# A deformable convolution's strips with four column groups, fills inside the strips, and clips of row distances on GpSimd

## What was changed

- The groups of taps become four and five. A contraction of four taps uses the four column groups once; of the fifth tap each column group does a quarter of the strip's rows. `add_strip` adds four partial sums in place of three.
- Only strip 0 is packed (by VectorE) and filled ahead; GpSimd packs the other seven, and the two fills of strip s + 1 take slots of the three mixing banks after the two halves of strip s, copied out by VectorE.
- In each half of a strip, the row distances of the first set (two taps) are clipped by GpSimd, `min(d, 1) - 1`, in place of ScalarE's `relu(1 - d)`; the sign goes into `conv_rep`, which GpSimd multiplies by -1 for those taps.
- Two of the sixteen writes of the normalised image move to GpSimd, and the split of the second half of the positions moves from ahead of strip 0 to the end of strip 1.

```diff
-GROUP_TAPS = (5, 4)
-SETS = (((0, 1), (2, 3), (4,)), ((0, 1), (2, 3)))
+GROUP_TAPS = (4, 5)
+SETS = (((0, 1), (2, 3)), ((0, 1), (2, 3), (4,)))
 MIX_DEPTH = 3
+ON_POOL = ((0, 0), (1, 0))
+BY_SCALAR = tuple(len(SETS[half]) - 1 for half in range(2))
...
-        packed = arena[:, 0:STRIPS * VPITCH * BANDS].rearrange("p (s x b) -> p s x b", s=STRIPS, b=BANDS)
+        n_a, n_b = (STRIP_BLOCKS * PATCH * k for k in GROUP_TAPS)
+        row_set = VPITCH * BANDS
+        packed = [arena[:, n_a + n_b + row_set * k:n_a + n_b + row_set * (k + 1)] for k in range(3)] \
+            + [hat_x_odd[:, row_set * k:row_set * (k + 1)] for k in range(2)] \
+            + [flat_quads[:, VPIX + 4 * BLK + row_set * k:VPIX + 4 * BLK + row_set * (k + 1)] for k in range(2)] \
+            + [work[:, n_b:n_b + row_set]]
+        packed = [a.rearrange("p (x b) -> p x b", b=BANDS) for a in packed]
...
-        hats_v = [work[:, 0:n_a], scratch[:, 0:n_b]]
+        hats_v = [scratch[:, 0:n_a], work[:, 0:n_b]]
...
-        REACH_SLOTS = {"turned": 2 * STRIP_BLOCKS, "spread": 3 * STRIP_BLOCKS + 1}
+        ORDER = []
+        for s in range(STRIPS):
+            ORDER += [("mix", s, 0, b) for b in range(STRIP_BLOCKS)]
+            ORDER += [("reach", "spread")] * (s == 1) + [("fill", 2 * s + 2)] * (s + 1 < STRIPS)
+            ORDER += [("mix", s, 1, b) for b in range(STRIP_BLOCKS)]
+            ORDER += [("reach", "turned")] * (s == 0) + [("fill", 2 * s + 3)] * (s + 1 < STRIPS)
+        SLOT = {what: n for n, what in enumerate(ORDER)}
...
-        U_BANK, V_BANK, SUM_BANK, MIX_BANKS, FILL_AT = 0, 2, 4, (5, 6, 7), (1, 2, 3, 5, 6, 7)
+        U_BANK, V_BANK, SUM_BANK, MIX_BANKS, FILL_AT = 0, 2, 4, (5, 6, 7), (2, 3)
...
-        QUADS_ON_SCALAR = ((0, 2), (1, 2), (2, 2), (3, 2), (0, 3), (1, 3))
-        QUADS_ON_VECTOR = ((0, 0), (0, 1), (1, 0), (1, 1), (2, 0), (2, 1), (3, 0), (3, 1), (2, 3), (3, 3))
+        QUADS_ON_SCALAR = ((0, 2), (1, 2), (2, 2), (3, 2), (0, 3))
+        QUADS_ON_VECTOR = ((0, 0), (0, 1), (1, 0), (1, 1), (2, 0), (2, 1), (1, 3), (3, 0), (3, 1))
+        QUADS_ON_POOL = ((2, 3), (3, 3))
...
+
+            pool.wait_ge(norm_ready, NORM_2 + 1)
+            for r, q in QUADS_ON_POOL:
+                const(quarter_write(pool.tensor_scalar, q, r), last_rows[r // 2])
+            for r in range(QUARTERS):
+                pool.wait_ge(quarters_ready[r], 3)
+            for k in range(2):
+                pool.wait_ge(last_rows[k], 2)
+            for s in range(1, STRIPS):
+                const(pack_patches(pool.tensor_copy, s), packed_up)
+
+            pool.wait_ge(conv_rep_loaded, 64)
+            for half, i in ON_POOL:
+                taps = conv_rep[:, GROUP_TAPS[0] * half + SETS[half][i][0]:GROUP_TAPS[0] * half + SETS[half][i][-1] + 1, :]
+                const(pool.tensor_scalar(taps, taps, -1.0, None, ALU.mult), consts_made)
+
+            for s in range(STRIPS):
+                for half, i in ON_POOL:
+                    pool.wait_ge(dist_v, sets_through(s, half - 1) + i + 1)
+                    down = hats_v[half][:, :, SETS[half][i][0]:SETS[half][i][-1] + 1, :]
+                    pool.tensor_scalar(down, down, 1.0, 1.0, ALU.min, ALU.subtract).then_inc(hat_vp, 1)
 
             def store_quads():
 
...
-            def pack():
-
-                for r in range(QUARTERS):
-                    v.wait_ge(quarters_ready[r], 3)
-                v.wait_ge(last_rows, QUARTERS)
-                for s in range(STRIPS // 2):
-                    pack_patches(v.tensor_copy, s).then_inc(packed_up[0], 1)
+            def pack_first():
+
+                v.wait_ge(quarters_ready[0], 3)
+                v.wait_ge(quarters_ready[1], 3)
+                v.wait_ge(last_rows[0], 2)
+                pack_patches(v.tensor_copy, 0).then_inc(first_packed, 1)
...
-                    v.wait_ge(hat_v, sets_through(s, half))
+                    v.wait_ge(hat_v, sum(BY_SCALAR) * s + sum(BY_SCALAR[0:half + 1]))
+                    v.wait_ge(hat_vp, 2 * s + half + 1)
...
-                for i in range(3):
+                for i in range(QUARTERS):
                     ins = v.scalar_tensor_tensor(x_own[rows, here], psum[QUARTER[i], SUM_BANK, :], near_flag[QUARTER[i], :], x_own[rows, here],
                                                  ALU.mult, ALU.add)
-                    if i < 2:
+                    if i + 1 < QUARTERS:
                         step(ins)
                 ins.then_inc(strips_added, 1)
 
+            def copy_fill(f):
+
+                at = SLOT["fill", f]
+                v.wait_ge(mixed, at + 1)
+                v.tensor_copy(*patch_copy(f, slot_bank(at))).then_inc(mix_read, 1)
+
             def dense_strips():
-                for f in range(0, 2 * STRIPS, 2):
-                    v.wait_ge(patches_turned, f + 1)
-                    v.tensor_copy(*patch_copy(f)).then_inc(patches_copied[0], 1)
                 for i in range(len(SETS[0])):
                     hats_across(0, 0, i)
-                split_positions(1)
                 find_patch_reach()
+                for r in range(QUARTERS):
+                    v.wait_ge(quarters_ready[r], 3)
+                for k in range(2):
+                    v.wait_ge(last_rows[k], 2)
                 add_bias()
                 for s in range(STRIPS):
                     for b in range(STRIP_BLOCKS):
                         weigh_block(s, 0, b)
-                        if b in (2, 5):
-                            hats_across(s, 1, b // 3)
+                        if b in (2, 5, 7):
+                            hats_across(s, 1, (2, 5, 7).index(b))
                     if s == 1:
                         find_near()
+                    if s + 1 < STRIPS:
+                        copy_fill(2 * s + 2)
                     if s:
                         add_strip(s - 1)
                     for b in range(STRIP_BLOCKS):
                         weigh_block(s, 1, b)
-                        if b in (1, 4, 6) and s + 1 < STRIPS:
-                            hats_across(s + 1, 0, (1, 4, 6).index(b))
+                        if b in (2, 5) and s + 1 < STRIPS:
+                            hats_across(s + 1, 0, b // 3)
                     if s == 0:
                         largest_patch_reach()
+                    if s + 1 < STRIPS:
+                        copy_fill(2 * s + 3)
+                    if s == 1:
+                        split_positions(1)
...
-            pack()
+            pack_first()
...
+                    if (half, i) in ON_POOL:
+                        continue
...
-                for f in range(1, 2 * STRIPS, 2):
+                for f in range(2):
                     act.wait_ge(patches_turned, f + 1)
-                    act.activation(*patch_copy(f), ACT.Identity).then_inc(patches_copied[1], 1)
+                    act.activation(*patch_copy(f, FILL_AT[f]), ACT.Identity).then_inc(patches_copied, 1)
...
-            def turn_patches():
-
-                for f in range(2 * STRIPS):
-                    if f >= len(FILL_AT):
-                        pe.wait_ge(patches_copied[f % 2], (f - len(FILL_AT)) // 2 + 1)
-                    pe.wait_ge(packed_up[f // STRIPS], f // 2 % (STRIPS // 2) + 1)
-                    for i in range(4):
-                        s, x = f // 2, EDGE * (4 * (f % 2) + i)
-                        last = pe.transpose(psum[0:SOURCES, FILL_AT[f % len(FILL_AT)], P * i:P * i + P],
-                                            packed[:, s, x:x + ACROSS, :].rearrange("p x b -> p (x b)"), ident[:, :])
-                    last.then_inc(patches_turned, 1)
+            def turn_patches(f, bank, done):
+
+                for i in range(4):
+                    s, x = f // 2, EDGE * (4 * (f % 2) + i)
+                    last = pe.transpose(psum[0:SOURCES, bank, P * i:P * i + P],
+                                        packed[s][:, x:x + ACROSS, :].rearrange("p x b -> p (x b)"), ident[:, :])
+                last.then_inc(done, 1)
+
+            def turn_first_patches():
+                pe.wait_ge(first_packed, 1)
+                for f in range(2):
+                    turn_patches(f, FILL_AT[f], patches_turned)
+
+            def turn_next_patches(f):
+
+                at = SLOT["fill", f]
+                pe.wait_ge(packed_up, f // 2)
+                pe.wait_ge(mix_read, at - MIX_DEPTH + 1)
+                turn_patches(f, slot_bank(at), mixed)
...
+                if s and half == 0 and b % 4 == 0:
+                    pe.wait_ge(mix_read, SLOT["fill", 2 * s + b // 4] + 1)
...
-                for k in range(GROUP_TAPS[half]):
-                    tap = GROUP_TAPS[0] * half + k
-                    last = pe.matmul(psum[QUARTER[tap % 3], SUM_BANK, :].rearrange("p (y b x) -> p y b x", y=EDGE, b=STRIP_BLOCKS), conv_rep[:, tap, :],
-                                     prod[half][:, :, k, :].rearrange("p b (y x) -> p y b x", y=EDGE), start=tap < 3, stop=tap >= 6)
```

(74 more changed lines are left out.)

5 lines of the change are left out of this document (2 added, 3 removed).

## What the kernel has to compute

```python
    x = x + _L0_conv_ref(_gn(x), ...)   # deformable 3x3, mask, batch norm, relu
    x = x + _L1_conv_ref(_gn(x), ...)   # 1x1 with signs
    x = x + _L2_conv_ref(_gn(x), L2_conv_offset_w, L2_conv_offset_b, L2_conv_deform_w, L2_conv_deform_b)
    x = x + _L3_conv_ref(_gn(x), ...)   # attention over the 4096 pixels

def _L2_conv_ref(x, offset_w, offset_b, deform_w, deform_b):
    offset = conv2d(x, offset_w, offset_b)          # 18 channels: dy and dx of 9 taps
    # ys, xs: pixel + tap + offset
    # vals[b, c, k, y, x] = bilinear sample of channel c at (ys, xs) of tap k
    out = jnp.einsum('bckhw,ock->bohw', vals, w.reshape(w.shape[0], C, KK))
    return out + b[None, :, None, None]
```

## Baseline

| what | value |
|---|---|
| time, median of 3 runs | 591.9 us (588.57 to 591.95) |
| profiled execution, its own time | 593.93 us |
| its span, slowest core | 592.2 us (cores 577.3 to 592.2) |
| PE busy | 475.7 us, 80% |
| DVE busy | 412.2 us, 70% |
| ACT busy | 343.3 us, 58% |
| POOL busy | 76.4 us, 13% |
| PE on the chain that ended last | 64% |

### Its profile

One profiled execution on the slowest core, in us unless ns is written; L12 is line 12 of the kernel. 1 busy time (PEld: TensorE's weight loads), 2 busy tenths in 40 slices (PEclk: granted clock), 3 DMA queues, 4 the chain that ended last, 5 costly groups with the idle time before them and its releaser, 6 DMA issues.

```text
span 592.2 us, 7133 instructions; the slowest of 8 cores (577.3 to 592.2 us)
## 1 busy us (share of the span) xinstructions
PE 475.7 (80%) x2512; PEld 260.8 (44%) x2512; DVE 412.2 (70%) x794; ACT 343.3 (58%) x425; POOL 76.4 (13%) x87
## 2 busy tenths in 40 slices
PE   0891789999999996245869889888884699799994
PEld 0351578888888885012524333333331133222221
DVE  5924659999999997878365665576664867675303
ACT  3855357667676763266467777877750453444552
POOL 7998000000000000300000000000000432100000
PEclk9997879999999999567859999999998555699998
DMA  4305943636464620000100000000000000000000
GB/s 80 74 27 88 137 107 97 140 94 135 99 138 102 122 51 2 1 0 1 26 15 11 0 0 1 0 2 1 1 0 4 1 1 1 0 2 0 6 0 4
DMA packets 25588, 23.22 MB, mean 39 GB/s; under 512 B 4414, under 2 KB 24710, under 8 KB 25414
## 3 DMA queue, kind: packets, MB, share of 16 engines
q1 hardware_dynamic: 25542, 22.65, 18.9%
HBM read 20.74 MB, written 1.18 MB: 37 GB/s over the span
## 4 chain that ended last, share of the span: by engine, by line
PE 64%; DVE 16%; ACT 7%; issue 5%; DMA 5%; SPq 2%; DVEq 0%; ACTq 0%
PE psum L1641 21%; PE psum L1746 8%; PE psum L1903 5%; PE psum L1756 5%; DMA products_or_attention<-positions 4%; PE psum L1873 3%; PE psum L1652 3%; PE psum L1894 3%; PE psum L1736 3%; PE psum L1895 2%; DVE tile_data L1018 2%; PE psum L1599 2%; PE psum L1856 2%; PE psum L1664 2%; DVE stats L724 2%
## 5 line engine op out<-in xcount | busy, mean ns | idle before, releaser
L1746 PE MATMUL psum<-e_rows_or_l_or_quad_rows,products_or_attention 126*128 126x320 f32 (+1 forms) x256 | 85.1, 454 | 9.3 <-DVE tile_data L1018 4.5
L1641 PE MATMUL psum<-e_rows_or_l_or_quad_rows 128*128 128x256 f32 x288 | 70.8, 404 | 16.0 <-ACT e_rows_or_l_or_quad_rows L1334 11.1
L1641 PE MATMUL psum<-e_rows_or_l_or_quad_rows,hat_x_odd_or_band_images 128*128 128x256 f32 x288 | 68.9, 385 | 0.3 <-ACT hat_x_odd_or_band_images L1368 0.3
L1641 PEld LDWEIGHTS psum<-e_rows_or_l_or_quad_rows 128*128 128x128 f32 x288 | 57.6, 205 | 24.7 <-issue 11.3
L1746 PEld LDWEIGHTS psum<-e_rows_or_l_or_quad_rows,products_or_attention 126*128 126x128 f32 x256 | 45.0, 198 | 52.6 <-issue 23.9
L801 DVE TENSOR_TENSOR and_products_or_weighted<-psum,tile_data 128x384 f32<-128x384 f32 x96 | 52.1, 542 | 18.7 <-PE psum L1641 18.4
L1206 DVE TENSOR_REDUCE maxes<-psum 128x1 f32<-128x512 f32 x64 | 41.3, 686 | 21.7 <-PE psum L1873 21.7
L1641 PEld LDWEIGHTS psum<-e_rows_or_l_or_quad_rows,hat_x_odd_or_band_images 128*128 128x128 f32 x288 | 52.2, 190 | 9.5 <-issue 3.0
L1447 ACT ACTIVATE e_rows_or_l_or_quad_rows<-psum 128x1024 f32<-128x1024 f32 (+1 forms) x40 | 37.3, 931 | 32.6 <-PE psum L1737 25.1
L1525 ACT ACTIVATE quads<-psum 128x1024 f32<-128x1024 f32 x32 | 32.8, 1024 | 37.2 <-PE psum L1895 37.2
L1018 DVE SCALAR_TENSOR_TENSOR tile_data<-and_products_or_weighted,psum 128x320 f32<-128x320 f32 x64 | 30.3, 485 | 32.9 <-PE psum L1746 32.3
(11 more groups left out here) (235 smaller groups left out, 863.1 us busy)
## 6 DMA issues: line engine op xcount, KB each, us to landing
products_or_attention<-positions SPq DMA_DIRECT2D x30, 576.0 KB, 8.6
products_or_attention<-positions SPq DMA_DIRECT2D x4, 288.0 KB, 14.7
oth_or_stacked_positions<-in_x SPq DMA_DIRECT2D x4, 256.0 KB, 4.8
positions<-scratch SPq DMA_DIRECT2D x4, 256.0 KB, 2.2
oth_or_stacked_positions<-quads SPq DMA_DIRECT2D x16, 40.0 KB
x_own_packed<-in_x_packed SPq DMA_DIRECT2D x1, 512.0 KB, 5.1
off_w<-in_off_w SPq DMA_DIRECT2D x9, 3.4 KB, 3.7
conv_rep<-in_conv_w SPq DMA_DIRECT2D x4, 36.0 KB, 6.9
```

Source lines behind the costliest of these rows:

```text
L1641: last = pe.matmul(MIX[ky][:, PAIR_TAP * kx:PAIR_TAP * (kx + 1)], hat_x[n % 2][:, 3 * ky + kx, :], img_t[:, 2 * n + ky:2 * n + ky + ROWS4, ...
L1746: pe.matmul(psum[:, MIX_BANKS[at % MIX_DEPTH], 0:PATCH * k], patches[0:SOURCES, s, b, :], hats_u[half][0:SOURCES, b, :, :].rearrange("p k ...
```

## Timing with the edit

The kernel now needs 0.69% more time.

The changed kernel takes 594.28 us, the median of 8 runs (before, beside it: 590.76), and the ratio is 1.0069 with a 95% interval of 1.004 to 1.0098: slower by 0.7%, where 581 had been forecast.

A forecast was written before the change was run, and what follows sets the result against it. It took TensorE as close to full in the strips, with VectorE limiting each strip's second half after the change. Start-up -7 and -5, split +3.5, strips -2, last strip -1 gave -11.5 us, about 580.5; predicted 581, range 573 to 589.

The forecast's parts named there:

- The contraction: In the strips: one round 1.0 us, the new pair about 1.0 and 1.25, so 1.5 us saved per strip.
- The strips' length: Eight strips: 17.7 us each for 18.0, 2 us in all, and about 1 at the last strip, without fill.
- The split inside: Second split moved behind strip 1: about 3.5 us come back there, as it blocks VectorE.
- The start-up: Ahead of the strips: first spread 7 us earlier, about 5 more saved before the first product.
- The rival named for a slower end: In every strip GpSimd's clips delay VectorE or come late: 2 us each, 596 us; slower by over 1% had 0.10.
- the clips are off the path: In the strips: ScalarE's clip of 1.15 us is off the path, so moving it gives little.

## Looking back

### Why the prediction was wrong

The forecast was 581 us with a range of 573 to 589; measured were 594.28 (0.7% slower than before, 0.4 to 1.0). The main cause: the change moves work into the strips, most of it onto VectorE, where TensorE can be only three slots ahead of it. Per strip that is a fourth addition (0.77 us) and two copies of fills (1.36 us) on VectorE and the fills' transposes (1.2 us) on TensorE, and once the split (4.5 us before, 5.35 in its new place). TensorE's waits for VectorE, the fills' own time and the strips in which its clock fell took back more than the contraction in four column groups gave. Three runs show it. With four groups alone, put into the kernel before, the time was 584.41 us (ratio 0.9885) and a strip took 16.96 us; before it took 18.03. With the change whole but the fills left out of the strips it was 584.68 us (0.9903) and 17.40 us a strip; the whole change takes 18.46. And with three of the four additions left out, two more than the change added, TensorE's instructions unchanged, it was 579.45 us (0.9795) and 17.04 us. The first two put the loss on what came with the four groups, above all the fills; the third shows that it is VectorE that holds the strip. How the fills' 1.06 us per strip divide between VectorE's copies and TensorE's transposes stays open.

For this layer the forecast added up to -11.5 us, and +4.6 came. Of the 16 us between them the undisturbed length of the strips makes about 5.3, the start-up 5.2, the fallen clock 3.2 and the split 2.2. So the strips' miss and the start-up's are of one size; without the start-up's the layer would have lost nothing, but gained nothing either.

What each step of the forecast became:

- **The contraction: right.** One round of four column groups was put at 1.0 us and the pair at 1.0 and 1.25. It takes 1.00, and 1.22 with the fifth tap's quarters. Where nothing else changed it gained 1.07 us per strip of the 1.5 it saves on TensorE.
- **The strips' length: the step that failed.** 17.7 us per strip were forecast, 18.46 measured. TensorE's saving of 1.5 less 1.0 for the fills leaves 17.5, so the forecast put VectorE's 2.2 us of added work at some 0.2 us of the strip. The work added had been priced about rightly (1.4 and 0.77 us on VectorE; 1.0 on TensorE for two fills, which take 1.2), and VectorE was named as the limit of the second half. What was mis-sized is how far that limit reaches: VectorE's copy, four additions and first product last about 4.3 us, and TensorE then stands 1.6 us (0.31 with four groups alone, where no copy stands ahead of the additions). TensorE's work fell by 0.4 us per strip, from 15.97 to 15.55, and the strip grew by 0.43. The interval between contractions that holds the additions is 10.40 us, where with four groups alone in the kernel before it is 8.41 (with the four-tap mixes in that half, not the five-tap ones).
- **The clock: missing from the forecast.** The trace of before shows a granted clock of 1.00 in the strips from 324 us on, and the forecast had no term for its falling. In the changed kernel it is 0.91 from 360 to 400 us on all eight cores, after strips in which TensorE repeatedly stood still for VectorE; three strips took 19.1 to 19.8 us in place of 18.46, 3.2 us together. In the two runs that lightened VectorE (no fills inside; one addition) no strip after the one with the split was lengthened so. When the split alone was moved away the drops stayed, in other strips. But with four groups alone it fell in the last one or two strips too (17.6 to 17.9 us in place of 16.96), and with no fills inside it lengthened no strip behind the split's, though TensorE waited up to 1.0 us for VectorE in a strip. So that the waits cause the drops is read from this company and isn't shown; no run set the clock by itself.
- **The split inside: undersized.** 3.5 us were forecast; the strip that holds it takes 24.14 us against 18.46, so 5.7 us, a part of which goes with a granted clock of 0.83 from 320 to 340 us on that core. On VectorE the split itself took 5.35 us there (331.52 to 336.87). Moved back ahead of the strips it costs 3.7 us there (the first product at 39.2 us of the layer instead of 35.5), and the layer is 2.5 us shorter.
- **The start-up: half of what was forecast.** 12 us were expected, 6.8 came (42.3 to 35.5 us from the start of the layer to the first product). The first spread came 3.4 us earlier, not 7: it waits for the first split, which now takes 7.2 us (271.74 to 278.96) and took 4.5 before (276.24 to 280.75), as four of its operations run beside GpSimd's packing (1.06 to 1.25 us each; the same ones, later, 0.41 to 0.75). It also starts 0.9 us later in the layer (13.55 us after its start, 12.67 before), and the two together are the 3.6 us that are missing. From there to the first product 3.4 us were gained, not 5. With the split kept ahead, the rest of the start-up's changes, the fills moved away among them, give 3.1 us (42.3 to 39.2).
- **The rival named for a slower end: not the one that came.** It had GpSimd's clips late or in VectorE's way. With the clips back on ScalarE a strip takes 18.46 us just the same, and the kernel 593.45 us (ratio 1.0048, 1.0022 to 1.0074, which overlaps the changed kernel's interval). In strips at the full clock the clips are off the path, as forecast, at 3.66 us each. In the profiled executions the layer was 2.7 us shorter with the clips on ScalarE, by fewer lengthened strips; whole runs don't resolve that.

Part by part of the change, in us of this layer's time, each from a run that had it or left it out: four groups -6.3 (188.2 to 181.9); fills moved into the strips +9.6 there and, with the other changes of the start-up, -3.1 ahead of them; split moved inside +2.5. That makes +2.7 of the +4.6 measured. The rest is about what the clips on GpSimd cost in the profiled execution (192.8 against 190.1), which whole runs don't resolve, and effects that don't simply add up.

The row that could have told: three additions of 2.30 us in a row, in 11.6 us of work for VectorE in 18, already stood where TensorE waited 1.15 us for ScalarE. TensorE's longest waits of two strips in the kernel before (total us, times, longest):

```profile
PE psum L1736 <- ACT and_products_or_weighted L1447: 2.3, 2, 1.1
```

That wait hid the additions: with a fourth one, and nothing but the contraction changed beside it, TensorE stood 0.31 us more, for VectorE. The Trainium skill, page "Perfetto Trace Analysis", section "Optimizing Scalar/DVE Operations", says that breaking up instructions may help where an unsaturated VectorE makes bubbles on another engine. Here VectorE has 13.5 us in 18.46. What was tried is near to that: with its four additions, already instructions of their own, spread over the half and the split ahead, a strip took 18.21 us and the kernel 591.45, little better, as TensorE then waited 1.1 us for the last addition at the contraction.

### What to carry to other kernels

A change that saves TensorE time and pays with work on the engine that empties its banks has to be priced by the half stage in which that work falls: here, with three slots of lead, a block of about 4 us on VectorE stopped TensorE for 1.6, though VectorE was idle a quarter of the time. Try the parts of such a change one by one: here one part alone was worth 1.15%, and what came with it, the fills above all, took it all back. A forecast that takes TensorE's clock of before for granted can miss a term: here three strips were 3.2 us longer by it, and no run shows what made it fall. And look at what a small operation that others wait for will run beside: VectorE's first split took 7.2 us beside GpSimd's copies, 4.5 without them.

### What the runs showed of the hardware that was not expected

GpSimd's `min, subtract` of 128 x 1024 fp32 took 3.63 us, 3.5 ns per element of a partition, where its plain copies of 128 x 462 took 1.04 us and ScalarE's clip 1.15.

Its copies slowed VectorE, and its clips did so at their start and near their end. Changed kernel, in order of time, the second split (the clip of GpSimd beside it runs from 334.10 to 337.73):

```profile
331.52 0.41 DVE L1025 TENSOR_SCALAR scratch<-scratch 128x512 f32<-128x512 f32 x1
...
332.89 0.75 DVE L1029 SCALAR_TENSOR_TENSOR tile_data<-quads,per_row,scratch 128x512 f32<-128x512 bf16 x1
...
334.10 3.63 POOL L671 TENSOR_SCALAR and_products_or_weighted<-and_products_or_weighted 128x1024 f32<-128x1024 f32 x1 [7.88 <-ACT and_products_or_weighted L1489]
334.14 1.54 DVE L1032 TENSOR_TENSOR tile_data<-tile_data,quads 128x512 f32<-128x512 f32 x1
...
336.18 0.69 DVE L1035 TENSOR_TENSOR quads<-tile_data,quads 128x512 bf16<-128x512 f32 x1
```

The subtraction that starts 0.04 us after the clip takes 1.54 us; a like one two microseconds later, beside the same clip, takes 0.69, as before. With the split ahead of the strips, an L1025 that started 2.8 us into a clip of 3.77 us, and ended after it, took 1.25 us. Beside GpSimd's copies, L1025 took 1.06 us in place of 0.41. The Trainium skill, page "SBUF — State Buffer", section "SBUF: two separate sides", says that VectorE and GpSimd share a pair of ports as an exclusive lock held for the whole instruction, for VectorE's operations with two SBUF inputs among others. The packing agrees with such a lock; the 0.69 us beside the running clip does not, and the measurement decides.
